# Decoder layer: who takes the cross-attention sums out of PSUM

## What was changed

In the step `x_sums` of a pair's last key tile, ScalarE waits for the last matmul into the sums and copies `SUMS[0]` to `sumT_x`; VectorE waits for that copy and adds `SUMS[1]`. VectorE's own copy, and its wait for it, go. On ScalarE the copy stands where `x_sums` stands in the list of steps, after the exponentials of `x_scores` u+2.

```diff
-DVE_STEPS = {"s": 8, "x": 35}
+DVE_STEPS = {"s": 8, "x": 33}
...
-        sums_taken = C_("cross_sums_taken", XH // 2)
+        half_copied, sums_taken = C_("cross_half_copied", XH // 2), C_("cross_sums_taken", XH // 2)
...
+                    elif name == "x_sums" and i % KT == KT - 1:
+                        act.wait_ge(probs_used.sem, probs_used.of(sec.x, 2 * ROW_TILES * (i + 1)))
+                        nc.scalar.activation(sumT_x[:], SUMS[0], ACT.Copy).then_inc(half_copied.sem, 1)
...
                         if j == KT - 1:
-                            dve.wait_ge(probs_used.sem, probs_used.of(sec.x, 2 * ROW_TILES * (i + 1)))
-                            step(V.tensor_copy(sumT_x[:], SUMS[0]))
+                            dve.wait_ge(half_copied.sem, half_copied.of(sec.x, i // KT + 1))
                             V.tensor_tensor(sumT_x[:], SUMS[1], sumT_x[:], ALU.add).then_inc(sums_taken.sem, 1)
```

## The program it belongs to

```python
x = x + self_attention(layernorm(x))                      # 16 heads of 16, causal
x = x + cross_attention(ctx_768, layernorm(x), mask, ...) # 4 heads of 64; keys: 1601 of the context and 512 of x
x = x + moe_ffn(layernorm(x))                             # 8 experts, top 2, capacity 768
# inside cross_attention:
attn = softmax(where(mask, einsum('bhid,bhjd->bhij', qn, kn), -max))
out  = einsum('bhij,bhjd->bhid', attn, v)                 # "the cross sums" are this product
return out @ Wo.T + bo
```

## The kernel as it stood

| | value |
|---|---|
| median of 3 runs | 2131.72 us |
| profiled execution, its own time | 2129.69 us |
| span in the profile | 2127.9 us |
| PE busy (matmul) | 1844.0 us, 87% |
| DVE busy | 1139.5 us, 54% |
| ACT busy | 778.8 us, 37% |
| POOL busy | 385.4 us, 18% |
| mean granted TensorE clock | 0.954 of full speed |

### Profiler output for the unedited kernel

The page is one execution under the profiler, slowest core; times in us unless marked ns, Lnnn a source line. Parts: engine busy times, 40 slices in busy tenths (PEclk is TensorE's granted clock), DMA queues, the critical chain, the costliest instruction groups (busy, mean ns, idle before and its releaser), DMA issues. The chain is left out here.

```text
span 2127.9 us, 33083 instructions
## 1 busy us (share of the span) xinstructions
PE 1844.0 (87%) x11503; PEld 1011.5 (48%) x11503; DVE 1139.5 (54%) x2408; ACT 778.8 (37%) x1210; POOL 385.4 (18%) x404
## 2 busy tenths in 40 slices
PE   3778889888988998899889988989899929999995
PEld 2335336433643364345434533453355326776864
DVE  6626864685568556855684667467744621201101
ACT  1033453345244534453445344534443703122030
POOL 1004001400240033003300230033005010312303
PEclk8689999999999999999999999999999969999997
DMA  7507001700170017002600250034000013522414
GB/s 251 59 12 114 10 2 42 122 1 2 43 122 1 2 42 123 2 1 80 85 2 21 85 60 2 21 85 48 2 11 8 1 41 113 120 82 62 103 43 106
DMA packets 101566, 113.46 MB, mean 53 GB/s; under 512 B 9216, under 2 KB 96097, under 8 KB 101256
## 3 DMA queue, kind: packets, MB, share of 16 engines
q1 hardware_dynamic: 87360, 89.17, 20.5%
q0 software_dynamic: 9984, 12.77, 3.4%
q10 hardware_dynamic: 4048, 9.29, 1.2%
HBM read 75.04 MB, written 42.53 MB: 55 GB/s over the span
## 5 line engine op out<-in xcount | busy, mean ns | idle before, releaser
L610 ACT ACTIVATE pr_x<-psum,key_bias,k_inv 128x512 f32<-128x512 f32 x416 | 299.9, 773 | 293.4 <-PE psum L875 292.4
L1152 DVE TENSOR_TENSOR xn_x<-xn_x,pr_x 128x1024 f32<-128x1024 f32 x240 | 292.3, 1218 | 52.9 <-ACT pr_x L610 51.1
L875 PE MATMUL psum<-qT,xk 64*64 64x512 f32 x2176 | 300.5, 622 | 2.5 <-DVE sumT_x L1157 1.6
L887 PE MATMUL psum<-pr_x,xv 64*64 64x512 f32 x2176 | 290.3, 603 | 0.0
L1027 DVE TENSOR_REDUCE nmax<-psum 128x1 f32<-128x512 f32 (+3 forms) x512 | 222.4, 484 | 69.4 <-PE psum L736 67.6
L594 ACT ACTIVATE pr_s<-psum 128x512 f32<-128x512 f32 x320 | 174.2, 608 | 168.1 <-PE psum L736 99.3
L488 POOL TENSOR_TENSOR inv_r<-var_r,minus_half 128x4 f32<-128x4 f32 x8 | 8.1, 1008 | 886.0 <-DVE var_r L1002 886.0
L1367 PE MATMUL psum<-w,hT 128*128 128x256 f32 x768 | 166.4, 379 | 0.0
L1355 PE MATMUL psum<-xeT,w 128*128 128x384 f32 x512 | 165.8, 486 | 0.0
L1413 DVE TENSOR_TENSOR oe<-psum,b 128x512 f32<-128x512 f32 x24 | 16.6, 692 | 274.1 <-PE psum L1367 274.1
L1315 ACT ACTIVATE hT<-psum,b 128x384 f32<-128x384 f32 x128 | 74.3, 580 | 236.0 <-PE psum L1355 236.0
(11 more groups left out here) (226 smaller groups left out, 2466.4 us busy)
## 6 DMA issues: line engine op xcount, KB each, us to landing
w<-in_L_ffn_w SPq DMA_DIRECT2D x16, 1024.0 KB, 9.7
parts<-pr_s SPq DMA_DIRECT2D x48, 256.0 KB, 2.4
q_stack<-parts SPq DMA_DIRECT2D x48, 256.0 KB, 8.9
k_stack<-parts SPq DMA_DIRECT2D x48, 256.0 KB, 19.8
cb<-in_ctx SPq DMA_DIRECT2D x8, 1152.0 KB
xe<-expert_in SPq DMA_DIRECT2D x8, 792.0 KB, 6.4
expert_in<-xn_x ACTq DMA_DIRECT2D x12, 512.0 KB, 7.9
xn_s<-in_x SPq DMA_DIRECT2D x8, 512.0 KB, 3.8
```

The source lines that it names most:

```text
L610: nc.scalar.activation(pr_x[:, (2 * i + hh) % NPX, :], SX(k - 2 + hh), ACT.Exp, bias=bias, scale=k_inv[:, j * XH + h:j * XH + h + 1]).then ...
L875: mm(dst[to:to + XD, :], xk[lo:lo + XD, hp, j * P + to:j * P + to + XD], qT[lo:lo + XD, hp, :], start=True, stop=True, tile_position=(lo, to),
L887: mm(SUMS[rt][to:to + XD, :], xv[lo:lo + XD, j, 2 * hp + hh, :], pr_x[lo:lo + XD, (2 * i + hh) % NPX, :], start=j == 0, stop=j == KT - 1, ...
L1152: V.tensor_tensor(added, both_heads(i - 1) if j == 1 else added, both_heads(i), ALU.add).then_inc(tiles_added.sem, 1)
```

## Forecast, written ahead of the run

The prediction took a chain through three engines (copy, add, TensorE's restart) to bound the kernel where the change acts. Its terms, 4.6 + 0.3 - 0.6 = 4.3 us slower, gave 2135.5 us, range 2131 to 2140 us.

## On the chip

Slower: a run takes 0.93% more time than it did.

The changed kernel took 2150.76 us (median of 9 runs, 2146.96 to 2158.53) against 2130.88 us before (9 runs, 2121.35 to 2140.65): ratio 1.0093, 95% interval 1.0072 to 1.0115. It is about 20 us slower; 2131 to 2140 us was forecast. The profiled execution after has a span of 2149.0 us, 21.1 us above the 2127.9 us of before.

What follows compares the result with a forecast made beforehand.

Steps and rivals of the forecast that it cites:

- The handover gets later by 0.65 us in each of seven turns, and 0.3 us in the closing section, 4.9 us: First pair's end: ScalarE's copy, behind two exponentials, starts 0.74 us later; TensorE restarts about 0.65 us later, 4.6 + 0.3 us.
- At the second pair nobody waits; the closing section saves 0.6 us there: Second pair's end: the copy nearly fits ScalarE's 0.86 us idle; in the closing section it runs beside VectorE's last addition.
- The waits of 10.0 us are all that this handover costs, so neither direction can bring much: First pair's end: TensorE waits for VectorE 1.2 us in each of seven turns, 1.6 us in the closing section.
- The strongest way to a slower kernel, 2144 us: VectorE's late maxima make TensorE wait: Maxima queued behind the late add: each turn loses about 1.8 us; slower by over 0.5% had chance 0.07.
- ScalarE's extra work: Rival from the experiments, without a chance: the cost is work held up on ScalarE by its 16 copies.
- The sum: Whole kernel: 4.6 + 0.3 - 0.6 = 4.3 us slower, predicted as 2135.5 us; within 0.5% had chance 0.90.

## Looking back

### Why the prediction was wrong

The measured cause: TensorE's clock. At the end of the first pair of heads TensorE idles until both PSUM banks with the sums are taken. The change put ScalarE's copy behind two exponentials and lengthened that idle time from 1.2 to 1.7 us in the loop. Right behind it the granted clock fell to 1.2 GHz in three of the seven loop turns and in the closing section; over the next 19.1 us its mean was 0.73 to 0.82 of full speed there. Before, it fell right behind this wait nowhere. That costs 17.2 us more than before and the longer waits themselves 4.2 us; the two profiled executions lie 21.1 us apart. With TensorE fed seven discarded matmuls during the same late handover, the changed kernel came to 1.0010 times the kernel before (0.9990 to 1.0031), where the change alone gave 1.0093.

- *The handover gets later by 0.65 us in each of seven turns, and 0.3 us in the closing section, 4.9 us.* Right in mechanism: the waits grew by some 0.5 us a turn and 0.4 us in the closing section, 4.2 us in all. ScalarE's copy began 0.11 us before the recorded end of the exponentials (259.15 against 257.81 + 1.45).
- *At the second pair nobody waits; the closing section saves 0.6 us there.* In the loop right. In the closing section the add began 0.66 us after VectorE's last addition of probabilities instead of 0.75, so 0.1 us was saved: the sums end too late for the copy to run beside that addition.
- *The waits of 10.0 us are all that this handover costs, so neither direction can bring much.* This step failed. It took a wait to cost its own length. Half a microsecond more of idle time cost 2.2 us on average over eight handovers, in slow matmuls behind it (17.2 / 8), and 4.3 us at each of the four where the clock fell. Nothing in the sum had a term for the clock, and the range, 2131 to 2140 us, left out 2150.76 us for that reason.
- *The strongest way to a slower kernel, 2144 us: VectorE's late maxima make TensorE wait.* Slower it was, but not so: TensorE's main wait for the maxima went from 27.0 to 26.0 us (the first row is of the kernel before). And with TensorE fed, VectorE's add was as late as in the changed kernel and the loss was gone.

```profile
PE psum L723 <- DVE nmax L1027: 27.0, 54, 0.6
...
PE psum L726 <- DVE nmax L1030: 26.0, 51, 0.6
```

- *ScalarE's extra work.* It isn't the cause. With VectorE alone slowed by a second copy, ScalarE as before, the kernel took 1.0103 times its time (1.0061 to 1.0144). With ScalarE making all the copies, but at the first pair ahead of its exponentials, it took 0.9993 (0.9971 to 1.0014).
- *The sum.* The forecast lies half a microsecond below its own terms: 4.3 us on 2131.72 us make 2136.0 us, not 2135.5. Nothing hangs on that. By what the waits measured its terms come to 4.1 us (4.2 - 0.1), so without the clock the forecast would have been near.

The trace before held half a warning. In two of its seven turns the 19.1 us behind this handover read 0.91 and not 1.00. But the clock fell there over 5 us behind the restart, behind `x_head`; in the first 5 us it was 1.00. So the trace showed that the clock can fall in this stage, not that this wait was close to bringing it down.

The clock has two levels in these rows: eight matmuls of 512 columns take 1.04 or 1.95 us. The Trainium skill ("TensorE: Matmul & The Clock Gate", Part 1) describes it so: the slow state is the default, and "activity releases the throttle"; the trace agrees in that the half clock followed an idle time of 1.7 us in three turns and one of 1.2 us in none. The same wait of 1.74 us was followed by 0.73 in one turn and by 1.00 in another. The same part of the page says that the monitor's window runs freely, without regard to the kernel; that could be why, and no run here shows it.

### What to carry to other kernels

Where TensorE waits, look at the granted clock behind the wait before taking the wait at its own length, and see in the timeline just where it falls. Half a microsecond more of waiting cost several times its length here, though right behind the shorter wait the clock had never fallen. Work moved to a less busy engine starts only where it stands in that engine's order; what counts on a chain is when that engine is free, not its share of busy time. If a wait can't be shortened, something for TensorE to do in it can hold the clock; where the wait doesn't bring the clock down, as in the kernel before, it gained nothing (0.9988, 0.9966 to 1.0010).

### What was not expected of the hardware

The clock's answer is steep: with 1.2 us of wait the 5 us behind it read 1.00 in all seven turns, with 1.7 us in the same place 0.61 to 0.66 in three of them, and a stretch at 0.73 costs 5.2 us (0.27 x 19.1 us). It is also uneven with the same instructions: behind the wait of 1.7 us the clock held in the other four turns. In the closing section it fell behind 2.0 us of wait in the changed kernel and held behind 2.2 us with VectorE slowed; why stays open. Of 25 runs of the kernel before, the fastest, 2123.24 us, had a mean granted clock of 0.957 and the slowest, 2150.30 us, one of 0.945, so its scatter goes in part with the clock. Why some turns fall to 0.91 behind `x_head`, with or without the fed matmuls, stays open.
